# Heads of two attention layers go through memory to the output projection's rows, in place of turns on TensorE

## The chip, the cores and the metric

The kernel runs on one core of a Trainium2 chip. The metric is the device time of one execution in microseconds. The core has TensorE (PE in the rows, its weight loads PEld), VectorE (DVE), ScalarE (ACT), GpSimd (POOL) and SyncE (SP, which here issues DMAs); each runs its own instructions in program order and waits on semaphores. TensorE writes to PSUM, and GpSimd reads and writes SBUF only.

## What is computed

Eight sequences of 512 tokens, 256 wide, pass through eight residual layers in float32: attention with decay, routed experts, attention with rotary positions (here "rope"), routed experts, causal attention, routed experts with capacity, attention with rotary positions on latent keys and values (here "latent"), routed experts. The two layers of the change share one function. Cut to what matters, the reference has:

```
qkv = (x @ Wqkv).reshape(b, l, 3, H, DH)          # rope; H = 16 heads of DH = 16
q = q * cos + rotate_half(q) * sin                 # the same for k
scores = jnp.einsum('bqhd,bkhd->bhqk', q, k) * scale
attn = jax.nn.softmax(scores, axis=-1)
out = jnp.einsum('bhqk,bkhd->bqhd', attn, v)
return out.reshape(b, l, d) @ Wo
```

The latent layer takes `x` itself as queries and keys and values through a width of 128, with biases.

## The kernel before

`mha_pairs` builds both layers. It goes through NB = 8 sequences ("batches" here). A batch has STEPS = 32 steps `u`. At each step TensorE issues `exp_scores` (two matmuls of 16 wide heads into one of three PSUM slots `scores`, for ScalarE's exponential of 128x1024) and `max_scores` for 16 steps later (two matmuls into another slot, for VectorE's maximum, `maxima`). A slot is given again once ScalarE or VectorE has emptied it, in one fixed order (`place`, `wait_slot`). Every second step has `value_sums`: four matmuls that add a key tile's probabilities times values into PSUM `out_heads`. `Vaug` holds 16 value columns and 16 columns of ones per head, so of the 32 rows of a head's result rows 0 to 15 are the sums and row 16 is the total by which they are divided. Eight steps finish a group of four heads.

Everything else that TensorE does goes through one PSUM bank, `work` (`psM`), one use at a time, at the even steps that the table `USES` names: `xT` (turns of the normalised input), `k`, `q`, `v` (projections for the next batch), `OT` (four turns of a finished group of heads to token rows), `aT` (turns of the scaled rows back to columns, `attnT`), `Wo` (output projection). `OF_BATCH` says for which batch.

A group's way is: ScalarE copies it to SBUF (`take_heads`, `Osb`), `OT` turns it, VectorE takes reciprocals and scales (`normalise_heads`, `attn`), `aT` turns two groups, ScalarE copies to `attnT`, `Wo` multiplies, VectorE adds to `X` and takes its statistics (`add_out`). GpSimd normalises inputs two batches ahead and computes the rotation of keys and queries (`cosines`, `rotary_sum`, `high_part`, `low_part`). SyncE writes these as parts to memory (`write_parts`), loads them back half a batch at a time (`load_half`), and does the same with the maxima (`write_rows`, `load_rows`). It issues in program order; a wait there holds all that stands behind.

After the last batch come the uses of `END_USES`, and then the next layer begins on all engines.

## Time and profile before

| | us |
|---|---|
| three runs, median (lowest to highest) | 2863.63 (2855.62 to 2877.01) |
| profiled execution, its own time | 2863.38 |
| its span, first to last instruction | 2861.7 |
| rope layer, first exponential's scores to last instruction | 971 to 1428 |
| latent layer, the same | 2138 to 2586 |

Busy shares of the whole span are 81% for TensorE, 68% VectorE, 54% ScalarE, 32% GpSimd. They mix eight layers; the rows below are of single batches. Times in rows count from the start of the span.

### The profile page before, as it was taken

Reading aid. Unit: us, or ns where it says so; the run is one execution under the profiler, and the core shown is the slowest. Engines: PE = TensorE matmul, PEld = TensorE weight load, DVE = VectorE, ACT = ScalarE, POOL = GpSimd, SP = SyncE. Lnnn points to the kernel's source line nnn. Section 1 sums busy time; section 2 is a strip of 40 time slices with the busy share of each in tenths; the row PEclk is TensorE's granted clock in tenths of the full one; section 3 lists DMA queues with packets and bytes.
Section 4 is the critical chain, followed back from the end, with each engine's and each line's share of the span. In section 5 each row is a group of like instructions: output and inputs, shape, how many; then the busy total and the mean of one; then the engine's idle time right before and its main releaser. Section 6 shows DMA issues by size and latency. Waiting matters only on the chain. (4 is left out here: it accounts for less than half of the span.)

```text
span 2861.7 us, 40653 instructions
## 1 busy us (share of the span) xinstructions
PE 2307.3 (81%) x13550; PEld 1157.4 (40%) x13550; DVE 1942.2 (68%) x4549; ACT 1535.9 (54%) x2426; POOL 913.9 (32%) x851
## 2 busy tenths in 40 slices
PE   4799999999666699999757678379848999984698
PEld 2334444443444233333246456246512333323465
DVE  5788878787544888888563354577568888864343
ACT  2377767677523477777652333255417777772122
POOL 0232223330034253544024300345406545413211
PEclk7799999999878799999978899589959999995799
DMA  7566555651145212121026200456342121204242
GB/s 241 177 190 179 179 182 176 200 173 46 54 152 167 62 52 63 52 63 55 16 93 186 78 1 1 166 195 222 122 125 63 51 68 52 63 24 149 94 147 75
DMA packets 193507, 318.32 MB, mean 111 GB/s; under 512 B 29286, under 2 KB 155273, under 8 KB 188565
## 3 DMA queue, kind: packets, MB, share of 16 engines
q1 hardware_dynamic: 177764, 266.31, 30.1%
q0 software_dynamic: 15536, 49.41, 5.0%
q8 instruction: 111, 1.82, 0.3%
q14 instruction: 96, 0.78, 0.1%
HBM read 164.41 MB, written 151.59 MB: 110 GB/s over the span
## 5 line engine op out<-in xcount | busy, mean ns | idle before, releaser
L1816 DVE CUSTOM_DVE_ANT_0 decay_junk<-decay_scores_q,decay_corr 128x512 bf16<-128x512 f32 x512 | 338.6, 685 | 114.9 <-PE decay_scores_q L1553 113.2
L1733 ACT ACTIVATE decay_probs<-decay_scores_k 128x512 f32<-128x512 f32 x512 | 294.7, 597 | 193.2 <-PE decay_scores_k L1572 157.2
L2426 ACT ACTIVATE rope_probs<-rope_scores,rope_escale 128x1024 f32<-128x1024 f32 x256 | 282.8, 1116 | 131.3 <-PE rope_scores L2305 129.8
L2426 ACT ACTIVATE latent_probs<-latent_scores,latent_escale 128x1024 f32<-128x1024 f32 x256 | 281.8, 1116 | 129.5 <-PE latent_scores L2305 128.2
L2503 DVE TENSOR_REDUCE rope_mx<-rope_scores 128x2 f32<-128x1024 f32 x256 | 308.7, 1222 | 59.0 <-PE rope_scores L2292 57.6
L2503 DVE TENSOR_REDUCE latent_mx<-latent_scores 128x2 f32<-128x1024 f32 x256 | 307.6, 1221 | 49.1 <-PE latent_scores L2292 48.5
L1553 PE MATMUL decay_scores_q<-decay_KS,decay_QS 96*128 96x512 bf16 x512 | 205.8, 403 | 37.0 <-DVE decay_mx L1816 23.0
L1569 PE MATMUL decay_scores_k<-decay_QS,decay_KS 99*128 99x384 bf16 (+3 forms) x512 | 157.3, 308 | 14.4 <-DMA decay_QS<-decay_mT 6.5
L1597 PE MATMUL decay_out_heads<-decay_probs,decay_Vaug 128*32 128x512 f32 x1024 | 143.3, 633 | 0.8 <-DVE decay_probs L1828 0.8
L2318 PE MATMUL latent_out_heads<-latent_probs,latent_Vaug 128*32 128x512 f32 x1024 | 137.2, 608 | 6.7 <-ACT latent_Osb L2417 4.1
L2318 PE MATMUL rope_out_heads<-rope_probs,rope_Vaug 128*32 128x512 f32 x1024 | 136.4, 605 | 6.0 <-ACT rope_Osb L2417 4.1
L208 PE MATMUL experts_logits_results<-experts_we,experts_xT 128*128 x384 | 115.8, 431 | 16.0 <-issue 6.2
L2292 PE MATMUL latent_scores<-latent_KS,latent_QS 48*128 48x512 f16 x512 | 101.9, 396 | 33.1 <-ACT latent_probs L2426 19.1
L1569 PEld LDWEIGHTS decay_scores_k<-decay_QS,decay_KS 99*128 99x128 bf16 x512 | 49.5, 97 | 178.6 <-issue 88.7
L2292 PE MATMUL rope_scores<-rope_KS,rope_QS 48*128 48x512 f16 x512 | 101.5, 395 | 20.1 <-DVE rope_mx L2503 7.9
L348 DVE TENSOR_TENSOR experts_y<-experts_logits_results,experts_be 128x256 f32<-128x256 f32 x96 | 39.7, 424 | 109.3 <-PE experts_logits_results L208 73.7
L2127 POOL TENSOR_TENSOR rope_fc<-rope_f,rope_tab 128x512 f32<-128x512 f32 x28 | 35.8, 1277 | 236.2 <-DVE rope_sh L2495 236.2
L2305 PE MATMUL latent_scores<-latent_QS,latent_KS 50*128 50x512 f16 x512 | 99.8, 389 | 12.2 <-DVE latent_mx L2503 11.6
L58 POOL DMA_INDIRECT dispatched<-experts_XN,experts_slot x64 | 62.7, 979 | 145.1 <-DVE experts_slot L337 100.2
L765 ACT ACTIVATE experts4x_hT<-experts4x_inner 128x512 f16<-128x512 f32 x64 | 38.2, 597 | 126.8 <-PE experts4x_inner L669 126.8
L2305 PE MATMUL rope_scores<-rope_QS,rope_KS 50*128 50x512 f16 x512 | 99.3, 387 | 8.6 <-DVE rope_mx L2503 8.0
L1572 PE MATMUL decay_scores_k<-decay_QS,decay_KS 99*128 99x256 bf16 (+2 forms) x384 | 105.4, 275 | 0.0
(455 smaller groups left out, 5135.3 us busy)
## 6 DMA issues: line engine op xcount, KB each, us to landing
decay_KS<-decay_parts_dram SPq DMA_DIRECT2D x64, 384.0 KB
decay_QS<-decay_parts_dram SPq DMA_DIRECT2D x64, 384.0 KB
decay_parts_dram<-decay_parts SPq DMA_DIRECT2D x56, 384.0 KB, 3.1
experts3x_w<-in_w_dram SPq DMA_DIRECT2D x16, 1024.0 KB, 11.1
weight_parts<-experts3x_w SPq DMA_DIRECT2D x8, 2048.0 KB, 7.5
experts4x_w<-weight_parts SPq DMA_DIRECT2D x8, 2048.0 KB, 8.0
decay_parts_dram<-decay_parts SPq DMA_DIRECT2D x56, 256.0 KB, 3.2
experts_xin<-dispatched SPq DMA_DIRECT2D x96, 128.0 KB
```

The lines of the kernel that those rows point to most:

```text
L208: last = pe.matmul(psL[:, n % 2, 0:D], xT[:, n % 2, c, :], we[:, c, bass.ds(at, D)], start=(c == 0), stop=(c == 1))
L1553: pe.matmul(psA[:, A_BANK[k], :], QS[0:96, 0, c, hh, qt * P:(qt + 1) * P], KS[0:96, NV - 1, c, hh, :], start=True, stop=True).then_inc(a_r ...
L1569: last = pe.matmul(psB[:, s % 2, 0:end], KS[:, 1, c, hh, keys], QS[:, 0, c, hh, 0:end], start=True, stop=True)
L1572: last = pe.matmul(psB[:, s % 2, end:S], KS[:, 0, c, hh, keys], QS[:, 1, c, hh, end:S], start=True, stop=True)
L1597: last = pe.matmul(psO[32 * h:32 * h + 32, :], Vaug[:, b % 2, kt, 4 * grp + h, :], probs[:, (b * 16 + kk) % PSLOTS, h, :], start=(kt == 0) ...
L1733: act.activation(probs[:, (b * 16 + kk) % PSLOTS, h, :], psB[:, s % 2, :], ACT.Exp, scale=scale).then_inc(exp_done, 1)
L1816: dve.tensor_tensor_reduce(junk[:, a % 2, :], psA[:, A_BANK[k], :], corr[:, qt, :], 1.0, -3.0e38, ALU.mult, ALU.max, mx[:, grp % 2, qt, h: ...
L2292: last = pe.matmul(psS[:, slot_of("top", n), y, :], QS[rows, nb % 2, c, l, qt * P:(qt + 1) * P], KS[rows, nb % 2, c, l, :], start=True, st ...
L2305: last = pe.matmul(psS[:, slot_of("exp", b * STEPS + u), y, :], KS[rows, b % 2, c, l, kt * P:(kt + 1) * P], QS[rows, b % 2, c, l, :], star ...
L2318: last = pe.matmul(psO[32 * h:32 * h + 32, :], Vaug[:, b % 2, kt, 4 * grp + h, :], probs[:, kk % 2, h, :], start=(kt == 0), stop=(kt == 3))
L2426: act.activation(probs[:, kk % 2, 2 * (u % 2):2 * (u % 2) + 2, :], psS[:, slot_of("exp", n), :, :], ACT.Exp, scale=escale[:, 0:1]).then_in ...
L2503: dve.tensor_reduce(mx[:, grp % 2, :, hp, qt], psS[:, slot_of("top", n), :, :], AX.X, ALU.max).then_inc(a_done, 1)
```

## The change

The turns of heads (`OT`, `aT`), `normalise_heads` and the copies to `attnT` go. A finished group is copied to one of two `Osb` halves, and SyncE writes it to memory (256 KB). When two groups are there, SyncE loads the 8 heads' sums into 128 rows of `heads` (the layout that `attnT` has) and their totals, spread over 128x32, into `total`. VectorE takes the reciprocal (`invert_totals`, at u = 25 and u = 9 of the next batch), SyncE writes it (16 KB) and loads it back with each head's row repeated over 16 rows (`shares`, 256 KB), and GpSimd multiplies heads by shares into `attnT` (`scale_heads`, at u = 28 and u = 12 of the next batch). `Wo` waits for that and moves to u = 20 and 22; `v0` and `v1` move to u = 6 and 10.

```diff
-    USES = [(0, "k0"), (2, "q0"), (4, "OT3"), (6, "aT1"), (8, "Wo0"), (10, "Wo1"), (12, "OT0"), (14, "k1"), (16, "q1"),
-            (18, "v0"), (20, "OT1"), (22, "aT0"), (24, "v1"), (26, "xT0"), (28, "OT2"), (30, "xT1")]
+    USES = [(0, "k0"), (2, "q0"), (6, "v0"), (10, "v1"), (14, "k1"), (16, "q1"), (20, "Wo0"), (22, "Wo1"), (26, "xT0"),
+            (30, "xT1")]
-    END_USES = [(n, NB - 1) for n in ("OT3", "aT1", "Wo0", "Wo1")]
+    END_USES = [(n, NB - 1) for n in ("Wo0", "Wo1")]
+    INVERT_AT, SCALE_AT = (25, 9), (28, 12)
...
+            def write_heads(nb, grp):
+                n = nb * 4 + grp
+                sp.wait_ge(o_taken, n + 1)
+                sp.dma_start(headscr[n], Osb[:, n % 2, :]).then_inc(heads_written[n % 2], 16)
+            def load_heads(nb, c):
+                n = nb * 2 + c
+                for i in range(2):
+                    sp.wait_ge(heads_written[i], 16 * (n + 1))
+                if n >= 2:
+                    sp.wait_ge(heads_scaled, n - 1)
+                rows = headscr[2 * n:2 * n + 2].rearrange("g (h e) t -> (g h) e t", e=32)
+                sp.dma_start(total[:, :], rows[:, 16, :].rearrange("h (j i) -> h j i", i=32)).then_inc(total_loaded, 16)
+                sp.dma_start(heads[:, c, :], rows[:, 0:16, :]).then_inc(heads_loaded[c], 16)
+            def write_shares(nb, c):
+                n = nb * 2 + c
+                sp.wait_ge(rec_done, n + 1)
+                sp.dma_start(recscr[n].rearrange("h (j i) -> (h j) i", i=32), rec[:, :]).then_inc(rec_written, 16)
+            def load_shares(nb, c):
+                n = nb * 2 + c
+                sp.wait_ge(rec_written, 16 * (n + 1))
+                sp.dma_start(shares[:, c, :], recscr[n].unsqueeze(1).to_broadcast([8, 16, S])).then_inc(shares_loaded[c], 16)
...
-                elif kind == "OT":
-                    pe.wait_ge(o_taken, nb * 4 + (n + 1))
...
-                elif kind == "aT":
...
+                    if kind == "Wo":
+                        pe.wait_ge(heads_scaled, 2 * nb + 2)
...
-                act.copy(Osb[:, :], psO[:, :]).then_inc(o_taken, 1)
+                if n >= 2:
+                    act.wait_ge(heads_written[n % 2], 16 * (n // 2))
+                act.copy(Osb[:, n % 2, :], psO[:, :]).then_inc(o_taken, 1)
...
+            def invert_totals(nb, c):
+                n = nb * 2 + c
+                dve.wait_ge(total_loaded, 16 * (n + 1))
+                if n:
+                    dve.wait_ge(rec_written, 16 * n)
+                dve.reciprocal(rec[:, :], total[:, :]).then_inc(rec_done, 1)
...
+            def scale_heads(nb, c):
+                n = nb * 2 + c
+                pool.wait_ge(heads_loaded[c], 16 * (nb + 1))
+                pool.wait_ge(shares_loaded[c], 16 * (nb + 1))
+                if nb:
+                    pool.wait_ge(m_ready, turn["Wo1", nb - 1] + 1)
+                pool.tensor_tensor(attnT[:, c, :], heads[:, c, :], shares[:, c, :], ALU.mult).then_inc(heads_scaled, 1)
```

The order of the instructions moves at three places. On TensorE, in a middle batch of the rope layer, from the second output product on, before (u = 10 to 13; L2305 are scores for exponentials, L2292 for maxima, L2318 value sums, L2269 a turn):

```order
L2278 MATMUL rope_work<-rope_wo,rope_attnT 128x256 x4
L2305 MATMUL rope_scores<-rope_QS,rope_KS 128x512 x2
L2292 MATMUL rope_scores<-rope_KS,rope_QS 128x512 x2
L2318 MATMUL rope_out_heads<-rope_probs,rope_Vaug 32x512 x4
L2305 MATMUL rope_scores<-rope_QS,rope_KS 128x512 x2
L2292 MATMUL rope_scores<-rope_KS,rope_QS 128x512 x2
L2269 MATMUL rope_work<-ident_sb,rope_Osb 128x128 x4
L2305 MATMUL rope_scores<-rope_QS,rope_KS 128x512 x2
L2292 MATMUL rope_scores<-rope_KS,rope_QS 128x512 x2
```

and changed (u = 22 to 25; the same kinds are L2354, L2341, L2367):

```order
L2327 MATMUL rope_work<-rope_wo,rope_attnT 128x256 x4
L2354 MATMUL rope_scores<-rope_QS,rope_KS 128x512 x2
L2341 MATMUL rope_scores<-rope_KS,rope_QS 128x512 x2
L2367 MATMUL rope_out_heads<-rope_probs,rope_Vaug 32x512 x4
L2354 MATMUL rope_scores<-rope_QS,rope_KS 128x512 x2
L2341 MATMUL rope_scores<-rope_KS,rope_QS 128x512 x2
L2354 MATMUL rope_scores<-rope_QS,rope_KS 128x512 x2
L2341 MATMUL rope_scores<-rope_KS,rope_QS 128x512 x2
L2367 MATMUL rope_out_heads<-rope_probs,rope_Vaug 32x512 x4
```

The pair behind the output product has no use of the work bank any more.

On SyncE, rope layer, from the first parts of the next batch (L2192) to the load of its first half (L2203), with the maxima's write and load (L2210, L2219), before:

```order
L2192 DMA rope_parts_dram<-rope_parts 128x2x512
L2192 DMA rope_parts_dram<-rope_parts 128x512
L2210 DMA rope_tops_dram<-rope_mpT 4x32x32
L2192 DMA rope_parts_dram<-rope_parts 128x2x512
L2192 DMA rope_parts_dram<-rope_parts 128x512
L2219 DMA rope_QS<-rope_tops_dram 2x1024 x2
L2203 DMA rope_KS<-rope_parts_dram 48x2048 x2
L2203 DMA rope_QS<-rope_parts_dram 48x2048 x2
```

and changed, from the same parts on (L2200) to the same load of the half (L2211), with the shares (L2251, L2257) and a group (L2234):

```order
L2200 DMA rope_parts_dram<-rope_parts 128x2x512
L2200 DMA rope_parts_dram<-rope_parts 128x512
L2200 DMA rope_parts_dram<-rope_parts 128x2x512
L2200 DMA rope_parts_dram<-rope_parts 128x512
L2218 DMA rope_tops_dram<-rope_mpT 4x32x32
L2251 DMA rope_shares_dram<-rope_rec 128x32
L2227 DMA rope_QS<-rope_tops_dram 2x1024 x2
L2257 DMA rope_shares<-rope_shares_dram 128x1x512
L2234 DMA rope_heads_dram<-rope_Osb 128x512
L2211 DMA rope_KS<-rope_parts_dram 48x2048 x2
L2211 DMA rope_QS<-rope_parts_dram 48x2048 x2
```

The maxima's write stands behind both parts now; the shares' write and load and a group's write stand ahead of the load of the half.

At the end of the rope layer TensorE has, before, the last value sums (L2318), two turns (L2269, L2272) and the output products (L2278):

```order
L2305 MATMUL rope_scores<-rope_QS,rope_KS 128x512 x4
L2318 MATMUL rope_out_heads<-rope_probs,rope_Vaug 32x512 x8
L2269 MATMUL rope_work<-ident_sb,rope_Osb 128x128 x4
L2272 MATMUL rope_work<-ident_sb,rope_attn 128x128 x4
L2278 MATMUL rope_work<-rope_wo,rope_attnT 128x256 x8
```

In their place SyncE has, changed, ahead of the output products, the last group's write, the loads of totals and heads, and the shares' write and load:

```order
L2234 DMA rope_heads_dram<-rope_Osb 128x512
L2244 DMA rope_total<-rope_heads_dram 128x1x32
L2245 DMA rope_heads<-rope_heads_dram 128x1x512
L2251 DMA rope_shares_dram<-rope_rec 128x32
L2257 DMA rope_shares<-rope_shares_dram 128x1x512
```

Five transfers, four of them one after the other, replace the turns there.

## Rows read from the trace of the kernel before

**Rows 1.** Windows view, rope: length, busy PE, PEld, DVE, ACT, POOL, clock, DMA.

```profile
1083.00:1139.00 56.00, 53.96 (x332) 18.89 (x332) 48.13 (x72) 41.70 (x46) 26.99 (x24) 1.00 0.23 58
```

**Rows 2.** Timeline, TensorE, rope: start, us, line, names, count, [idle before].

```profile
1150.74 0.39 PE L2305 MATMUL rope_scores<-rope_QS,rope_KS 50*128 50x512 f16 x2
...
1151.38 0.66 PE L2269 MATMUL rope_work<-ident_sb,rope_Osb 128*128 128x128 f32 x4
1151.97 0.39 PE L2305 MATMUL rope_scores<-rope_QS,rope_KS 50*128 50x512 f16 x2
...
1153.72 0.39 PE L2305 MATMUL rope_scores<-rope_QS,rope_KS 50*128 50x512 f16 x2
...
1156.70 0.39 PE L2305 MATMUL rope_scores<-rope_QS,rope_KS 50*128 50x512 f16 x2
...
1160.70 0.39 PE L2305 MATMUL rope_scores<-rope_QS,rope_KS 50*128 50x512 f16 x2
...
1164.70 0.39 PE L2305 MATMUL rope_scores<-rope_QS,rope_KS 50*128 50x512 f16 x2
...
1166.79 0.39 PE L2305 MATMUL rope_scores<-rope_QS,rope_KS 50*128 50x512 f16 x2 [0.89 <-DVE rope_mx L2503]
...
1168.32 0.39 PE L2305 MATMUL rope_scores<-rope_QS,rope_KS 50*128 50x512 f16 x2
```

**Rows 3.** Timeline, TensorE, rope layer, first pairs of the last batch.

```profile
1370.10 0.39 PE L2305 MATMUL rope_scores<-rope_QS,rope_KS 50*128 50x512 f16 x2
...
1371.76 0.39 PE L2292 MATMUL rope_scores<-rope_KS,rope_QS 48*128 48x512 f16 x2 [0.84 <-ACT rope_probs L2426]
...
1373.08 0.39 PE L2305 MATMUL rope_scores<-rope_QS,rope_KS 50*128 50x512 f16 x2
...
1376.26 0.39 PE L2305 MATMUL rope_scores<-rope_QS,rope_KS 50*128 50x512 f16 x2
```

**Rows 4.** Timeline, ScalarE, the same stretch.

```profile
1370.59 2.12 ACT L2426 ACTIVATE rope_probs<-rope_scores,rope_escale 128x1024 f32<-128x1024 f32 x2 [0.86 <-PE rope_scores L2305]
```

**Rows 5.** Timeline, VectorE, rope layer, the first output product's sum.

```profile
1159.37 0.65 DVE L2537 TENSOR_TENSOR X<-X,rope_work 128x512 f32<-128x512 f32 x1
```

**Rows 6.** Timeline, GpSimd, latent layer.

```profile
2320.53 1.26 POOL L2135 TENSOR_TENSOR latent_fc<-latent_fc,latent_sh 128x512 f32<-128x512 f32 x1
```

**Rows 7.** Timeline, VectorE, latent layer, the same moment.

```profile
2320.68 1.15 DVE L2514 SCALAR_TENSOR_TENSOR latent_mp<-latent_mx,latent_mp 128x16 f16<-128x16 f32 x1
```

**Rows 8.** Timeline, GpSimd, rope layer, first and last of the second half's rotations.

```profile
1175.46 1.29 POOL L2127 TENSOR_TENSOR rope_fc<-rope_f,rope_tab 128x512 f32<-128x512 f32 x1 [9.71 <-DVE rope_sh L2495]
...
1185.94 1.16 POOL L2148 TENSOR_TENSOR rope_parts<-rope_fc,rope_parts 128x512 f16<-128x512 f32 x1
```

**Rows 9.** Timeline, ScalarE, end of the rope layer.

```profile
1417.62 0.59 ACT L2417 COPY rope_Osb<-rope_out_heads 128x512 f32<-128x512 f32 x1 [1.19 <-PE rope_out_heads L2318]
```

**Rows 10.** Timeline, TensorE, end of the rope layer.

```profile
1421.12 1.99 PE L2278 MATMUL rope_work<-rope_wo,rope_attnT 128*128 128x256 f32 x8 [0.68 <-ACT rope_attnT L2388]
```

**Rows 11.** Timeline, SyncE's DMA issues, rope layer: write of tops, load of tops.

```profile
1145.09 0.52 SPq L2210 DMA_DIRECT2D rope_tops_dram<-rope_mpT  x1
1147.02 0.52 SPq L2219 DMA_DIRECT2D rope_QS<-rope_tops_dram  x2
```

**Rows 12.** DMA issues: out<-in, queue, count, KB each, median us to landing.

```profile
rope_parts_dram<-rope_parts SPq DMA_DIRECT2D x32, 256.0 KB, 2.2
...
rope_KS<-rope_parts_dram SPq DMA_DIRECT2D x32, 192.0 KB, 3.3
...
experts_wg<-in_gate_a_dram SPq DMA_DIRECT2D x2, 256.0 KB, 2.7
```

**Rows 13.** Timeline, VectorE, after the rope layer: a reciprocal of 128x32.

```profile
1430.92 0.36 DVE L351 RECIPROCAL X<-X 128x32 f32<-128x32 f32 x1 [3.04 <-ACT X L235]
```

**Rows 14.** Windows view, after the rope layer (columns as in rows 1).

```profile
1430.00:1435.00 5.00, 1.22 (x6) 1.25 (x7) 0.57 (x2) 3.05 (x7) 0.92 (x2) 0.53 0.95 351
```

**Rows 15.** Tile view, rope_work: count, ns min/median/max, first and last start.

```profile
L2278 PE MATMUL rope_work<-rope_wv,rope_xnT x128: 379/379/767, 938.1 to 1359.2; 128*128 128x256 f32 x128
```

More of the change, by code:

```diff
@@ L2093, in mha_pairs @@
         rec_done, bns_done, agg_done = sem("rec_done"), sem("bns_done"), sem("agg_done")
+        heads_written = [sem(f"heads_written{i}") for i in range(2)]
+        heads_loaded = [sem(f"heads_loaded{c}") for c in range(2)]
+        total_loaded, rec_written = sem("total_loaded"), sem("rec_written")
+        shares_loaded = [sem(f"shares_loaded{c}") for c in range(2)]
+        heads_scaled = sem("heads_scaled")
         tiles = {"wq": wq, "wk": wk, "wv": wv, "wo": wo, "tab": tab}
@@ L2233, in _ @@
                 load_rows(b, 1)
+                if b:
+                    write_heads(b - 1, 3)
+                    load_heads(b - 1, 1)
                 if more:
                     write_parts(b + 1, 0)
+                    write_parts(b + 1, 1)
                 write_rows(b, 2)
-                if more:
-                    write_parts(b + 1, 1)
+                if b:
+                    write_shares(b - 1, 1)
                 load_rows(b, 2)
+                if b:
+                    load_shares(b - 1, 1)
+                write_heads(b, 0)
                 if more:
@@ L2243, in _ @@
                 load_rows(b, 3)
+                write_heads(b, 1)
                 if more:
                     write_parts(b + 1, 2)
+                load_heads(b, 0)
+                if more:
                     write_parts(b + 1, 3)
@@ L2249, in _ @@
                     load_rows(b + 1, 0)
+                write_shares(b, 0)
+                write_heads(b, 2)
+                load_shares(b, 0)
+            write_heads(NB - 1, 3)
+            load_heads(NB - 1, 1)
+            write_shares(NB - 1, 1)
+            load_shares(NB - 1, 1)
         @block.tensor
@@ L2386, in take @@
                                     psM[:, :].rearrange("p (t h d) -> p t h d", t=2, d=16))
-                else:
-                    ins_ = act.copy(attnT[:, n, :], psM[:, :])
                 ins_.then_inc(m_taken, 1)
@@ L2433, in _ @@
                     for name, nb in uses_at(b, u - 1) if u else uses_at(b - 1, STEPS - 1):
-                        if name[:2] not in TURNED_BY_DVE:
+                        if name[:2] != "Wo":
                             take(name, nb)
             take_heads(NB - 1, 3)
-            take("aT1", NB - 1)
         @block.vector
@@ L2616, in _ @@
                             add_bias(b + 2)
+                    if b and u == SCALE_AT[1]:
+                        scale_heads(b - 1, 1)
+                    if u == SCALE_AT[0]:
+                        scale_heads(b, 0)
                     if b + 1 < NB and u in ROTATE_AT:
```

44 lines of the change are left out of this document (20 added, 24 removed).

## The prediction

> **What bounds the kernel now.** The change touches the loops over eight batches of the rope and the latent layer, and what follows them, so I read the stretch of one batch first, then the order of its instructions, then the layer's end. The windows view says that TensorE is busy 53.96 of 56 us in a middle batch of the rope layer, VectorE 48.13, ScalarE 41.70, GpSimd half [rows 1]. Read alone, that makes TensorE the bound and every turn taken from it a gain. The timeline of the double steps says otherwise. A batch has 32 steps, 16 pairs; each pair issues two score pairs to be exponentiated, two to be maximised, one set of value sums, and at its even step one use of the work bank. Reading from one first score matmul to the next gives a pair's length. A pair that carries a product (keys, queries, values, output) takes 1160.70 - 1156.70 = 4.00 us; a pair that carries a turn of heads takes 1153.72 - 1150.74 = 2.98 [rows 2]. Now a pair that carries nothing, early in the last batch: 1373.08 - 1370.10 = 2.98, too [rows 3]. There TensorE waits 0.84 us for ScalarE's exponential: the exponential starts 0.49 us after the score matmul [rows 4], the second maximum's matmul waits until it has left the scores' slot (1371.76), and behind that, in order, come the value sums and the next pair, 1.32 us later [rows 3]. That ring of 2.98 us is the bound of every light pair; a turn (0.59 us of the queue: 1151.38 to 1151.97) lies inside the wait. Heavy pairs are bound by TensorE, light ones by the ring.
>
> One light pair is longer: the one behind the two output products, 1168.32 - 1164.70 = 3.62, with a wait of 0.89 for VectorE [rows 2]. VectorE's adding and statistics of the two products start at 1159.37 [rows 5], and the maximum queued behind them frees the slot only at 1166.79, 7.42 us later.
>
> **The change part by part.** The sum is made against the profiled execution, 2863.38 us (span 2861.7), which is the median of the three runs, 2863.63, within 0.01%.
>
> The turns. Per batch four turns of the heads and two of the attention rows leave TensorE. All six sit in light pairs. Emptied pairs cost 2.98 [rows 3], so the removal is worth 0, although TensorE's busy time falls by 6 x 0.59 = 3.5 us a batch. The two ScalarE copies and four VectorE scalings that go with them lie beside the ring also: 0. If the ring were not there, they would be worth 3.5 us a batch (the first rival).
>
> The re-spread products. A batch still has eight heavy pairs in the rope layer and six in the latent layer. The values move from u = 18 and 24 to 6 and 10. This empties u = 18, a pair in which ScalarE's copy of a finished head group stands between the exponential and the value sums; such an empty pair takes 1376.26 - 1373.08 = 3.18 [rows 3], 0.20 more than another light pair. Seven batches, two layers: +2.8 us.
>
> The output products move from u = 8, 10 to u = 20, 22, both heavy before and after, and again followed by a light pair (u = 24). The same 7.42 us of VectorE follow them, so the 3.6 us pair moves with them: 0. What differs is GpSimd beside it. In the latent layer a tiny VectorE instruction of 128x16 took 1.15 us [rows 7] and ended when GpSimd's addition (2320.53 + 1.26 = 2321.79) did [rows 6]. Between u = 16 and 24 GpSimd runs its second pair of rotations back to back, 1175.46 to 1187.10 [rows 8], so the statistics' last copy at u = 21 can meet one of its instructions, and the pair at u = 24 grows by the rest of it. Bounds: -0.9 us a batch (the latent layer's present block goes away and none comes) to +1.28 (a whole GpSimd instruction). The phase is a matter of tenths; I take +0.3 for the six rope batches with a rotation in them, 0 for latent: +2.
>
> In the Trainium skill, SBUF — State Buffer (Who interferes with whom) gives the rule behind such a meeting: a VectorE instruction with two SBUF inputs, or in a two-port mode, and a GpSimd instruction shut each other out for a whole instruction, while one with a single SBUF input does not take part. By it the new reciprocal and the maxima are safe, and only the copy and the split of the maxima can be hit; row and rule agree at 1.15 us, and the sum stays as it is.
>
> The queue. SyncE gets, per batch, four writes of a head group (256 KB), two loads of totals, two of heads, two writes and two loads of shares. Most stand where SyncE waits anyway. Two are placed ahead of the load of the next batch's first half (keys and queries), and with the shares' write landing first, that load is issued about 2 us later than now. A small write holds its reader 1147.02 - 1145.09 = 1.93 us [rows 11]. TensorE needs the half at u = 16; adding the pairs and SyncE's steps, it lands about 29 us into the batch and is wanted at 28.3 (latent) to 29.1 (rope). I take 0, with bounds 0 and +1.0 us a batch, 12 batches.
>
> GpSimd's products (two a batch, 128x512, two SBUF inputs, as the rotation's first at 1.29 [rows 8]) are placed behind work it has finished well before the output products at u = 20. It waits there for the shares, and what is queued behind that wait is the rotation of u = 16, whose input comes later: 0. Cover gone, each would cost its own 1.3 us.
>
> The end of each layer. Here nothing hides anything. Now: the last copy of a head group ends at 1417.62 + 0.59 = 1418.21 [rows 9], and the first output product starts at 1421.12 [rows 10], 2.91 us later. Changed, a chain of single steps stands there: the write of the group, 2.2 as 256 KB of parts [rows 12]; the load of the totals (16 KB), which the trace lacks, bounded by 1.4 (a small write less its issue of 0.52 [rows 11]) and 3.3 (192 KB of keys), I take 2.2; the reciprocal 0.36 [rows 13]; the small write 1.93; the load of shares, 2.7 as 256 KB of gate weights (2.1 to 4.5); the product 1.29; some 0.3 of handovers. Together 11.0, so +8.1 (+6 to +11). The Trainium skill, DMA: Bandwidth & Descriptors (Anatomy of one DMA) puts a transfer at about 2.0 us plus its bytes at 436 GB/s; estimated by that page the four legs are 9.3 in place of my 9.0, and the end +8.4.
>
> TensorE is idle for those 11 us. Now it stops at the second product's end, and in the window from 1430 the granted clock is 0.53 [rows 14], mostly the lower of its two levels; so the two output products (1.99 each at full speed [rows 10]) will mostly run at 1.2 GHz, where a matmul of that line takes 767 ns and not 379 [rows 15]: +4.0. Bound below: 0, if the clock holds. The next layer starts at the lower level now as well, so it only moves. One layer's end: +12.1; two: +24.2 (12 to 30).
>
> The last batch. Its output products leave the half with maxima (two pairs from 4.00 to 2.98: -2.0) for the half without, where TensorE has less to do and two products of 1.99 [rows 10] add about +2.4, as part of them lies beside ScalarE's exponentials: 0.
>
> Sum: 24.2 + 2.8 + 2.0 = 29.0, so 2863.4 + 29.0 = 2892 us.
>
> **The rivals.** First, TensorE is the bound after all, and the turns come off: 3.5 us x 14 batches = -49, less the ends, +24: 2838. For it: 53.96 of 56 us [rows 1]. In the Trainium skill, Perfetto Trace Analysis (Identifying the Most-Contended Engine) one improves the engine with the highest occupancy, which is this rival, though the same section warns that TensorE's matmul share misleads. Against it: the empty pairs of 2.98 [rows 3]. It decides if an emptied pair falls under 2.5 us. This is the way to faster.
>
> Second, the queue: the half or the rows land late, and TensorE waits at u = 16 in every batch. At 1 to 2 us a batch this is +12 to +24 on top: 2904 to 2916. For it: my landing and need differ by less than 1 us; against it: most of the transfers' time is receipt, and the latent layer's u = 16 pair is empty, with 0.8 us of slack.
>
> Third, the clock holds at the end and the legs are short: +12 for the two ends, 2880; this is the lower part of the forecast. Fourth, GpSimd's product waits for shares so long that the output products wait at u = 20: over 2920; the shares have some 8 us of slack, so it is unlikely. That the turns are not removed can be excluded from the code.
>
> **How the numbers follow.** The forecast and its lower part 0.73, the first rival 0.08, the second 0.15, the fourth 0.04. About 1% (29 us) is what a measurement of this kernel can tell from no change. The forecast lies on that bound: 0.32 of it above, 0.41 within. Second and fourth: 0.17 above, 0.02 within. First: 0.04 faster, 0.04 within. So faster 0.04, within 0.47, slower 0.49. The range reaches from a clock that holds, short legs and no collision (2873) to ends at their upper bound with collisions in every rope batch and part of the queue's wait (2911).
>
> **What the profile of the changed kernel would show.** Emptied pairs at 2.98 to 3.2 us; TensorE's share in the loop down to about 0.89 with the batch still at 57 us; ScalarE's exponential named by TensorE's waits. The pair at u = 24 between 3.2 and 4.7. From the last copy of heads to the first output product some 11 us per layer, the products at about 3.9 us each. The forecast is wrong if batches are shorter than 55 us in the rope layer, or if TensorE is seen waiting for a DMA at u = 16.

## The result, and the profile after

The changed kernel takes 2898.36 us (median of ten, 2890.29 to 2904.30) where the kernel before took 2863.25 on the same chip (ten, 2855.62 to 2880.03): a ratio of 1.0118, interval 1.0097 to 1.0139. Forecast were 2892 within 2873 to 2911. The profiled execution of the changed kernel took 2906.88 us, 43.5 more than that of before, 8.5 above its own median; it splits as follows, each piece read from the start of one matmul or copy to the start of another; the 3.8 us between the last two rows are alike in both kernels.

| piece, before to after, us | rope | latent | forecast for both |
|---|---|---|---|
| seven batches (first scores to first scores) | 399.1 to 399.6 | 389.8 to 406.7 | +4.8 |
| last batch, to its last scores | 43.7 to 46.3 | 43.7 to 46.3 | 0 |
| last copy's start to the last output product's last matmul | 7.9 to 19.0 | 7.9 to 18.7 | +24.2 |
| sum of differences | +14.2 | +30.3 | +29.0 |

So the ends came about as forecast (+22.0). The rope loop lost 0.5 us where the sum had 3.4, and the latent loop 17 us where it had 1.4.

**The ring.** The windows view of the changed kernel, a rope batch and then most of the latent loop (columns as in rows 1):

```profile
1084.00:1140.00 56.00, 49.81 (x308) 16.12 (x300) 46.28 (x66) 39.32 (x44) 29.52 (x26) 1.00 0.33 97
2168.00:2540.00 372.00, 313.60 (x1962) 99.01 (x1960) 304.06 (x415) 259.17 (x273) 215.12 (x200) 0.97 0.33 94
```

TensorE is busy 49.81 of 56 us in the rope loop (53.96 before, [rows 1]) and a batch still lasts 57 us. The timeline of TensorE shows why, at a pair that lost its turn:

```profile
1150.02 0.39 PE L2354 MATMUL rope_scores<-rope_QS,rope_KS 50*128 50x512 f16 x2
...
1151.68 0.39 PE L2341 MATMUL rope_scores<-rope_KS,rope_QS 48*128 48x512 f16 x2 [0.84 <-ACT rope_probs L2476]
...
1153.00 0.39 PE L2354 MATMUL rope_scores<-rope_QS,rope_KS 50*128 50x512 f16 x2
```

1153.00 - 1150.02 = 2.98, the length of such a pair with a turn [rows 2], and the wait is for the exponential, 0.84, as in the empty pair of before [rows 3].

**The latent loop.** The second row above has a granted clock of 0.97; the same stretch of before had 1.00:

```profile
2163.00:2540.00 377.00, 344.64 (x2228) 118.42 (x2228) 332.77 (x481) 279.10 (x299) 193.35 (x180) 1.00 0.22 58
```

What TensorE's score matmuls waited for, in the waits view of before (total us, times, longest; the rows that differ most):

```profile
PE latent_scores L2305 <- DVE latent_mx L2503: 11.6, 14, 1.5
```

and of the changed kernel:

```profile
PE latent_scores L2354 <- DVE latent_mx L2552: 20.6, 16, 2.0
PE latent_scores L2341 <- DMA latent_QS<-latent_parts_dram: 8.0, 6, 2.4
PE rope_scores L2341 <- DMA rope_QS<-rope_parts_dram: 1.6, 4, 0.6
```

The two last are the half that lands late at u = 16. The first has two places. In each of six batches one wait, of 1.6 to 2.0, is in the pair behind the output products (u = 24). In five of them another, of 1.5 to 1.65, comes at u = 19, 4 us behind the late half: VectorE, held up by the late scores, has the split of the maxima and a shuffle for the rotation still to do before the next maximum frees a slot. So a late half costs twice. Timeline of the changed kernel, TensorE at all three places, then VectorE's shuffle ahead of the wait at u = 19:

```profile
2254.70 0.39 PE L2354 MATMUL latent_scores<-latent_QS,latent_KS 50*128 50x512 f16 x2 [1.98 <-DVE latent_mx L2552]
...
2255.24 1.66 PE L2367 MATMUL latent_out_heads<-latent_probs,latent_Vaug 128*32 128x512 f32 x8
...
2296.17 0.39 PE L2341 MATMUL latent_scores<-latent_KS,latent_QS 48*128 48x512 f16 x2 [1.22 <-DMA latent_QS<-latent_parts_dram]
...
2300.17 0.39 PE L2354 MATMUL latent_scores<-latent_QS,latent_KS 50*128 50x512 f16 x2 [1.65 <-DVE latent_mx L2552]
...
2354.59 0.61 PE L2341 MATMUL latent_scores<-latent_KS,latent_QS 48*128 48x512 f16 x2 [2.42 <-DMA latent_QS<-latent_parts_dram]
...
2355.99 1.93 PE L2367 MATMUL latent_out_heads<-latent_probs,latent_Vaug 128*32 128x512 f32 x8
```

```profile
2298.29 0.72 DVE L2544 STREAM_SHUFFLE latent_sh<-latent_f 128x512 f32<-128x512 f32 x1
```

And VectorE's copy of the statistics ahead of the wait at 2254.70, with the GpSimd instruction beside it:

```profile
2248.22 1.17 DVE L2593 COPY X<-latent_mv 128x4 f32<-128x4 f32 x1
...
2248.10 1.27 POOL L2143 TENSOR_TENSOR latent_fc<-latent_fc,latent_sh 128x512 f32<-128x512 f32 x1
```

Value sums that take 1.06 us elsewhere take 1.66 and 1.93 behind the waits of 1.98 and 2.42. The windows view cut there shows the clock:

```profile
2252.00:2255.60 3.60, 1.62 (x16) 0.43 (x16) 3.50 (x8) 1.70 (x3) 0.00 (x0) 1.00 0.32 109
2255.60:2259.00 3.40, 3.40 (x18) 0.98 (x12) 3.10 (x7) 2.11 (x3) 0.00 (x0) 0.50 0.26 74
2354.60:2358.00 3.40, 3.40 (x16) 0.60 (x18) 2.69 (x7) 1.11 (x1) 0.26 (x1) 0.50 0.00 0
```

The granted clock is 0.50 (1.2 GHz) in the stretch behind the wait. Apart from one in the first latent batch, which the kernel before has too, there are eight such falls in the seven latent batches, each with a wait of 1.6 to 2.4 us just ahead of it: five behind the output products, three behind the late half. Two more are in each last batch, behind waits of 2.0 us for the copy of a head group. The kernel before has none between the first batch of the latent loop and its end.

**The layer's end.** Timeline of the changed kernel, end of the rope layer (ScalarE, SyncE's issues, VectorE, GpSimd, TensorE):

```profile
1419.90 0.59 ACT L2467 COPY rope_Osb<-rope_out_heads 128x512 f32<-128x512 f32 x1 [1.19 <-PE rope_out_heads L2367]
1420.51 0.32 SPq L2234 DMA_DIRECT2D rope_heads_dram<-rope_Osb  x1
1422.57 0.60 SPq L2244 DMA_DIRECT2D rope_total<-rope_heads_dram  x1
...
1424.69 0.35 DVE L2576 RECIPROCAL rope_rec<-rope_total 128x32 f32<-128x32 f32 x1 [15.83 <-DMA rope_total<-rope_heads_dram]
1425.07 0.32 SPq L2251 DMA_DIRECT2D rope_shares_dram<-rope_rec  x1
1427.68 0.58 SPq L2257 DMA_DIRECT2D rope_shares<-rope_shares_dram  x1
1431.34 1.26 POOL L2664 TENSOR_TENSOR rope_attnT<-rope_heads,rope_shares 128x512 f32<-128x512 f32 x1 [13.99 <-DMA rope_shares<-rope_shares_dram]
1432.75 3.75 PE L2327 MATMUL rope_work<-rope_wo,rope_attnT 128*128 128x256 f32 x8 [12.92 <-POOL rope_attnT L2664]
...
1437.28 1.99 PE L2327 MATMUL rope_work<-rope_wo,rope_attnT 128*128 128x256 f32 x8 [0.78 <-DVE X L2585]
```

From the copy's end, 1420.49, to the first output product, 1432.75, are 12.26 us; before they were 2.91 [rows 9, 10]. The legs: write of the group 2.06, totals 2.12, reciprocal 0.35, small write 2.61, shares 3.66, product 1.26. The load of shares is the longest: its packets ran for 1.86 us, those of the group's write, as many bytes, for 0.83. The first product runs at the lower level (3.75), the second at the upper (1.99).

### The profile page after: what moved, and what is told of

It reads as the page before. It is cut to its first block and busy times, and to the rows that moved or that the text cites. A ratio compares the mean times of both kernels' runs of the same rounds, so it can differ in the third digit from the quotient of the medians.

```text
span 2905.1 us, 40103 instructions
## 1 busy us (share of the span) xinstructions
PE 2264.0 (78%) x13166; PEld 1121.1 (39%) x13166; DVE 1913.1 (66%) x4453; ACT 1516.2 (52%) x2394; POOL 954.0 (33%) x883
## 5 line engine op out<-in xcount | busy, mean ns | idle before, releaser
L2341 PE MATMUL latent_scores<-latent_KS,latent_QS 48*128 48x512 f16 x512 | 105.5, 410 | 56.4 <-ACT latent_probs L2476 39.3
L2367 PE MATMUL latent_out_heads<-latent_probs,latent_Vaug 128*32 128x512 f32 x1024 | 144.3, 637 | 6.5 <-ACT latent_Osb L2467 4.0
L2367 PE MATMUL rope_out_heads<-rope_probs,rope_Vaug 128*32 128x512 f32 x1024 | 137.7, 610 | 6.5 <-ACT rope_Osb L2467 4.0
L2341 PE MATMUL rope_scores<-rope_KS,rope_QS 48*128 48x512 f16 x512 | 101.6, 395 | 49.7 <-ACT rope_probs L2476 38.8
L2354 PE MATMUL latent_scores<-latent_QS,latent_KS 50*128 50x512 f16 x512 | 102.8, 402 | 21.1 <-DVE latent_mx L2552 20.6
L2354 PE MATMUL rope_scores<-rope_QS,rope_KS 50*128 50x512 f16 x512 | 99.2, 388 | 8.9 <-DVE rope_mx L2552 8.7
L1828 DVE COPY_PREDICATED decay_probs<-decay_later,decay_scores_q 128x512 f32<-128x512 uint32 x128 | 93.2, 728 | 12.1 <-ACT decay_scores_q L1737 12.1
```

What stands on the lines that cost most here:

```text
L2341: last = pe.matmul(psS[:, slot_of("top", n), y, :], QS[rows, nb % 2, c, l, qt * P:(qt + 1) * P], KS[rows, nb % 2, c, l, :], start=True, st ...
L2354: last = pe.matmul(psS[:, slot_of("exp", b * STEPS + u), y, :], KS[rows, b % 2, c, l, kt * P:(kt + 1) * P], QS[rows, b % 2, c, l, :], star ...
L2367: last = pe.matmul(psO[32 * h:32 * h + 32, :], Vaug[:, b % 2, kt, 4 * grp + h, :], probs[:, kk % 2, h, :], start=(kt == 0), stop=(kt == 3))
```

## The experiments

The theory after this reading: the turns were worth nothing in the ring; the ends cost what their chain lasts; and the loop loses time at u = 16 (late half), behind the output products (a wait that a turn used to fill), and in the clock that falls behind such waits. The rivals: TensorE is the bound, and something else takes the gain; or one of the three alone explains the loop. Ratios are to the kernel before on the same chip, each with its 95% interval; the changed kernel has 1.0118.

**The turns out of the kernel before.**

```diff
-    USES = [(0, "k0"), (2, "q0"), (4, "OT3"), (6, "aT1"), (8, "Wo0"), (10, "Wo1"), (12, "OT0"), ...
+    USES = [(0, "k0"), (2, "q0"), (8, "Wo0"), (10, "Wo1"), (14, "k1"), (16, "q1"),
+            (18, "v0"), (24, "v1"), (26, "xT0"), (30, "xT1")]
```

> The kernel before, with the turns of heads (OT, aT), their scalings and their copies to attnT taken out of the loop over the batches; only the last batch's end keeps them. It leaves out that the heads' results of all other groups reach the output (zeros stand there). My theory, the ring: the six emptied pairs stay at 2.98 us (3.18 where a head group is copied), the loop keeps its length within 1 us a batch, and the time is 2863 within 12 us; TensorE's busy time in a rope batch falls from 54 to about 50 of 56 us. Rival, TensorE is the bound: emptied pairs of 2.4 us, 3.5 us less a batch, about 2815 to 2820. Third, the granted clock falls inside the loop once TensorE waits more: the time rises by 5 to 15 us though work has gone.

2858.52 us, ratio 0.9988 (0.9967 to 1.0009). TensorE is busy 50.08 of 56 us in a rope batch, and five of the last six rope batches ahead of the final one last 56.69 to 56.88 us, against 56.72 to 56.92 before: the turns are worth nothing there. The sixth lasts 58.7, and four of six in the latent loop 57.0 to 57.1 instead of 55.5 to 55.7. Timeline and windows there:

```profile
2210.97 0.39 PE L2306 MATMUL latent_scores<-latent_QS,latent_KS 50*128 50x512 f16 x2 [2.07 <-DVE latent_mx L2505]
...
2211.51 1.94 PE L2319 MATMUL latent_out_heads<-latent_probs,latent_Vaug 128*32 128x512 f32 x8
```

```profile
2207.20:2211.60 4.40, 2.33 (x22) 0.53 (x24) 4.30 (x9) 2.42 (x3) 4.40 (x6) 0.99 0.68 161
2211.60:2215.00 3.40, 3.40 (x13) 0.74 (x14) 2.12 (x3) 1.83 (x2) 2.58 (x2) 0.51 0.25 46
```

This is the pair behind the output products. With the turn of 0.59 us in it the longest such wait was 1.5 and the pair 4.2 us long; without it the wait is 2.1, the pair still 4.2 us where the clock holds. Six latent batches have such a wait of 1.9 to 2.1; behind four the clock falls, and these are the batches of 57.1, so one fall costs 57.1 - 55.5 = 1.6 us. The ring theory holds. The third theory's mechanism is seen in the latent loop (443.4 us from first scores to last copy, 437.3 before), but its number is not: the time didn't rise. A few us in one loop can't be seen in the time of one execution: the layers ahead of the rope layer, which none of the edits here touches, last 958 to 971 us in the profiled executions of these kernels.

**The half first.**

```diff
                 write_rows(b, 2)
+                load_rows(b, 2)
+                if more:
+                    load_half(b + 1, 0)
                 if b:
                     write_shares(b - 1, 1)
-                load_rows(b, 2)
...
                 write_heads(b, 0)
-                if more:
-                    load_half(b + 1, 0)
                 write_rows(b, 3)
```

> The changed kernel, with SyncE's loads of the next batch's first half issued right behind the load of the maxima, ahead of the shares' write and load and of the group's write. Theory, the late half: the waits of 0.8 to 2.4 us at u = 16 go, the rope loop loses 2 to 3 us and the latent loop 6 to 9, together 2888 to 2891 where the changed kernel takes 2898. Rival, the half isn't what makes the latent batches longer (the copy that GpSimd blocks and the clock do): the waits go, the pairs before them or the clock take the time back, and the time stays at 2898 within 3.

2897.81 us (four executions), ratio 1.0134 (1.0087 to 1.0181): the rival's number. The waits for the DMA are gone from the waits view, but others have grown:

```profile
PE latent_scores L2353 <- DVE latent_mx L2551: 19.0, 16, 2.4
PE rope_scores L2353 <- DVE rope_mx L2551: 15.0, 12, 2.4
```

For the rope loop that was 8.7 in the changed kernel. The new waits are behind the output products (u = 25), and the clock falls there, three times in the rope batches and, apart from the first, three times in the latent ones. The seven rope batches take 407.7 us for 399.6, the latent ones 396.8 for 406.7. What takes the time back is in VectorE's rows: with the half early, its copies of the statistics meet GpSimd's rotation in the rope layer too, where they took 0.17 each in the changed kernel:

```profile
1237.73 1.30 DVE L2592 COPY X<-rope_mv 128x4 f32<-128x4 f32 x1
...
1237.73 1.27 POOL L2140 TENSOR_TENSOR rope_sh<-rope_sh,rope_tab 128x512 f32<-128x512 f32 x1
```

Eight of the twelve copies in the middle rope batches take 0.59 to 1.30, and nine of those in the latent ones 0.59 to 1.16. So the late half alone doesn't explain the loop.

**No last legs.**

```diff
-            write_heads(NB - 1, 3)
-            load_heads(NB - 1, 1)
-            write_shares(NB - 1, 1)
-            load_shares(NB - 1, 1)
...
-                        pe.wait_ge(heads_scaled, 2 * nb + 2)
+                        pe.wait_ge(heads_scaled, min(2 * nb + 2, 2 * NB - 1))
...
-            invert_totals(NB - 1, 1)
...
-            scale_heads(NB - 1, 1)
```

> The changed kernel without the last two groups' way at each layer's end: no write of the last two, no load, reciprocal, shares or product for them. The last batch's output products wait for the first two groups alone and take an older batch's numbers for the others, so half of the last batch's heads are wrong. Theory: the chain of transfers at the end costs its full length, 12.85 us from the last copy's start to the first output product, and the half-speed first product 1.8; without it a layer ends 13 to 15 us sooner and the time is 2868 to 2872. Rival, something else is late behind it (the next layer's inputs, the sums on VectorE): less than 9 us a layer, 2880 or more.

2861.26 us, ratio 1.0007 (0.9985 to 1.0028), 1.1% or 32 us below the changed kernel. The end of the rope layer, TensorE:

```profile
1409.87 1.07 PE L2364 MATMUL rope_out_heads<-rope_probs,rope_Vaug 128*32 128x512 f32 x8 [1.06 <-ACT rope_probs L2473]
1410.86 1.99 PE L2324 MATMUL rope_work<-rope_wo,rope_attnT 128*128 128x256 f32 x8
1413.63 1.99 PE L2324 MATMUL rope_work<-rope_wo,rope_attnT 128*128 128x256 f32 x8 [0.78 <-DVE X L2582]
```

The product follows the value sums at once, and both run at the upper level; from the last copy's start to the last matmul it is 4.3 us in both layers, 14.5 to 14.7 less than in the changed kernel. Two of them are 29 us. The time came out some 7 us under the theory's range, and the 3 us between 29 and 32 are within the intervals. The chain's full length is on the path, and nothing else is late behind it.

**Idle turns.**

```diff
+    USES = [(0, "k0"), (2, "q0"), (4, "id0"), (6, "v0"), (8, "id1"), (10, "v1"), (12, "id2"), (14, "k1"), (16, "q1"),
+            (18, "id3"), (20, "Wo0"), (22, "Wo1"), (24, "id4"), (26, "xT0"), (28, "id5"), (30, "xT1")]
...
+                elif kind == "id":
+                    for t in range(4):
+                        last = pe.transpose(psM[:, t * P:(t + 1) * P], ident[:, :], ident[:, :])
```

> The changed kernel with six idle uses of the work bank in each batch, four turns of the identity each, at light steps (u = 4, 8, 12, 18, 24, 28), emptied by a copy of one column on ScalarE. All of the result is still computed. Theory, the ring: the light pairs stay at 2.98 to 3.2 us and the turns cost nothing. If, besides, the latent loop's low-clock stretches come from TensorE's lighter load, they vanish here and the time falls by 5 to 10 us, to 2888 to 2893; if they come from the waits for the half at u = 16, they stay and the time is 2898 within 3. Rival, turns cost TensorE's time: +3.5 us a batch, 2940 to 2955.

2887.03 us, ratio 1.0087 (1.0057 to 1.0116): 24 turns more in every batch, and by the medians 9 us less than the changed kernel, though the intervals overlap. Latent loop, windows and waits:

```profile
2168.00:2540.00 372.00, 335.93 (x2170) 114.67 (x2170) 313.59 (x432) 268.40 (x320) 213.79 (x198) 1.00 0.34 98
```

```profile
PE latent_scores L2357 <- DVE latent_mx L2557: 14.6, 16, 1.1
...
PE latent_scores L2344 <- DMA latent_QS<-latent_parts_dram: 7.9, 6, 2.3
```

The longest wait behind the products is 1.1 in place of 2.0, and the clock is 1.00; from first scores to last copy the latent loop takes 442.3 us for 456.8. The waits for the half stay. Over the executions of each kernel the mean granted clock is 0.900 to 0.903 here, 0.896 to 0.901 in the changed kernel.

**No copy.**

```diff
-                    dve.bn_aggr(mv[:, t, :], st[:, t, :]).then_inc(agg_done, 1)
-                dve.wait_ge(agg_done, nb * 4 + (2 * j + 2))
-                dve.tensor_copy(MV[:, i:i + 2, :], mv[:, :, :])
+                    dve.bn_aggr(MV[:, i + t, :], st[:, t, :]).then_inc(agg_done, 1)
```

> The changed kernel, in which the statistics of the output sums are written straight to their place, without the copy that GpSimd's instructions can hold for up to 1.17 us. All of the result is computed. Theory, the clock: the pairs at u = 24 lose some 0.4 us in the rope layer and 0.4 to 1.5 in the latent one, 6 to 9 us in all, but the granted clock still falls inside the latent loop, so the time is 2889 to 2894 where the changed kernel takes 2896 to 2898. Rival, the meetings of VectorE and GpSimd are what makes the latent loop longer: the latent loop comes back to 440 us, and the time to 2880 or less.

2881.30 us (four executions), ratio 1.0099 (1.0069 to 1.0129): between the two expectations by the median (the profiled execution's latent loop is 441.4 us, with two falls left in the seven batches), and by the interval not apart from the changed kernel's 1.0118. The pairs at u = 24 tell more: they last 3.03 us in all twelve middle batches (3.38 and 3.75 to 4.96 in the changed kernel), so without the copy the waits behind the output products are down to 0.89. What is left are the late half's waits (6.6 us in the latent layer, the longest 2.5) and those at u = 19 behind them; both falls are there.

**All three edits, and the late half with the two others.** The first takes the earlier half, the idle turns and no copy; the second differs from it only in that the half's load, and the maxima's load ahead of it, stand where the change put them.

> The changed kernel with the load of the half ahead of the shares, the statistics without the copy, and the six idle uses of the work bank. All of the result is computed. Theory: with the idle turns the clock stays at its upper level in both loops, and then the late half's waits show as time, so that both loops come back to those of the kernel before, 446 and 436 us within 2; what is left is the two layer ends, 12 us each beside before, and the time is 24 us above before, within 4: 2881 to 2889 on this chip; against the kernel with the idle turns alone it is some 6 us less if that took 2887. Rival, the loops stay 4 us a layer longer, since GpSimd's products and the groups' transfers disturb them in another way: 2886 to 2892.

> The changed kernel with the idle turns and without the copy, but with the load of the half where the change has it, behind the shares. All of the result is computed. It differs from the kernel with all three edits in the place of that load alone. Theory: with the clock held, the waits for the half at u = 16 are time: 0.5 to 1.5 us in most batches, 6 to 12 us in all, so 1.005 to 1.007 of the kernel before, where all three gave 1.003. Rival: the half's waits lie beside waits that would come anyway (the second edit alone moved nothing): within 2 us of all three, 1.0025 to 1.0035.

All three: 2869.30 us, ratio 1.0030 (1.0013 to 1.0047). With the half late: 2886.09 us (five executions), ratio 1.0071 (1.0047 to 1.0095), at the upper end of its theory. All three bring the rope batches to 56.36 us, and no wait for the half is left. In the latent layer these remain, of which the first is the same in every kernel here:

```profile
PE latent_scores L2343 <- DVE latent_mx L2556: 7.9, 14, 1.2
...
PE latent_scores L2356 <- DVE latent_mx L2556: 5.2, 14, 0.7
```

With the half late, the longest wait for it is 2.8 us, and the clock falls behind it in spite of the idle turns:

```profile
2511.72 0.61 PE L2344 MATMUL latent_scores<-latent_KS,latent_QS 48*128 48x512 f16 x2 [2.79 <-DMA latent_QS<-latent_parts_dram]
```

```profile
2511.60:2515.00 3.40, 3.29 (x16) 0.52 (x18) 2.57 (x7) 1.11 (x1) 0.14 (x1) 0.50 0.00 0
```

So the place of these loads is worth 0.41%, 12 us, once nothing else takes it back; the two intervals touch, and the profiled loops, 6 and 14 us longer with the half late, point the same way. In the expectation for all three, the time came out 14 us lower than said. Half of that is in the loops (443.1 and 431.8 from first scores to last copy, 446 and 436 expected): the copy's removal was counted too low, as the next pair of runs shows. Where the other half is isn't shown.

**Better than both.** The kernel before without the copy, and with the second output product at u = 14, a heavy pair behind it:

```diff
-    USES = [..., (8, "Wo0"), (10, "Wo1"), (12, "OT0"), (14, "k1"), (16, "q1"), (18, "v0"), ...
+    USES = [..., (8, "Wo0"), (10, "k1"), (12, "OT0"), (14, "Wo1"), (16, "q1"), (18, "v0"), ...
```

> The kernel before, in which the statistics of the output sums are written straight to their place, without the copy. Theory: the pair behind the output products falls from 3.62 to some 3.3 us in the rope layer and from 4.2 to 3.3 in the latent one, 2 and 6 us over seven batches, time 8 us below before. Rival, the pair is held by the sums and the statistics themselves: the same time within 3 us.

> As the last, with the second output product moved to u = 14, behind which a heavy pair comes (u = 16; in the latent layer the first values go there from u = 18), and the second half's keys moved to u = 10. Theory: VectorE's sums and statistics then lie beside TensorE's own work, no pair is longer than 4.1 us, the light pair at u = 12 falls to 2.98, and the time is 12 to 16 us below before. Rival: VectorE's shifted copies of the next half's keys at u = 16 and 18 meet the second product's statistics, the wait moves to u = 18 or 20, and the time is that of the kernel without the copy alone.

Without the copy 2849.82 us, ratio 0.9967 (0.9952 to 0.9981); spread as well, 2845.83 us, 0.9962 (0.9946 to 0.9978). Rope batches go from 56.91 to 56.31 and 56.16 us, latent ones from 55.5 to some 54.9 and 54.44; the longest waits behind the products fall from 1.5 to 0.9. The second step is seen in the batches; the times don't tell it from the first, and its theory's 12 to 16 us weren't reached (11). Without the copy alone, the profiled execution, the slowest of its ten, lost in the last batches much of what the loops had gained: the clock fell there, and they took 47.5 and 46.0 us to their last scores for 43.7 before. Against the kernel without the copy, the one with all three edits is 0.63% slower, 18 us: that is the change's price with its loops mended. The rest of the change's 1.18%, 0.55% or 16 us, is what its loops had lost.

**Four idle turns at six steps of the last batch**, added to the last kernel:

> The kernel before without the copy and with the second output product at u = 14, and four idle turns at six steps of the last batch, where TensorE's work runs thin. All of the result is computed. Theory: the low-clock stretch in the last batch (some 4 us in each layer) goes, each layer ends 1 to 2 us sooner, and the time is 2 to 4 us below the kernel without them. Rival: the last batch is bound by ScalarE's exponentials, and the time stays within 1 us.

2846.36 us, ratio 0.9939 (0.9918 to 0.9960), where the kernel without these turns had 0.9962 (0.9946 to 0.9978): the times don't tell theory from rival. In the profiled executions the clock holds in the last batches now, and from first scores to last copy they take 48.0 us in both layers as against 48.7, less than the theory's 1 to 2 us. In the rope layer the clock then fell at the first of the end's output products (3.60 in place of 1.99).

**The end filled.** In the kernel with all three edits, 76 and then 112 idle turns ahead of the end's output products:

```diff
+            pe.wait_ge(m_taken, turn["Wo0", NB - 1])
+            for t in range(112):
+                pe.transpose(psM[:, t % 4 * P:(t % 4 + 1) * P], ident[:, :], ident[:, :])
```

> The kernel with the earlier half, no copy and the idle turns, and 76 more idle turns at each layer's end, where TensorE waits some 12 us for the last groups' way through memory. All of the result is computed. Theory: TensorE stays at its upper level, the first output product takes 1.99 us and not 3.75, and each layer ends 1.8 us sooner: 3 to 4 us below the kernel without them, 2865 to 2867, and the two legs of 9 to 10 us beside before remain. Rival: the level falls all the same, or the turns last longer than the wait and hold the product: 2869 or more. Second rival: the next layer's first instructions gain too, 8 us or more.

> As the kernel with the filled end, with 112 idle turns in place of 76: those took 8.5 us and left TensorE idle for another 5 us, and the first product still took 3.75 us. All of the result is computed. Theory: 112 turns of 0.112 us last 12.6 us of the 13.8, the level holds, both output products take 1.99 us, and each layer ends 1.8 to 3.6 us sooner than in the kernel without the turns (one or both of its products ran at half speed), 4 to 7 us in all: 1.000 to 1.001 of the kernel before, where it was 1.003. Rival: the level falls without the wait, and the products stay at 3.75 us.

76 turns: 2870.22 us, ratio 1.0020 (0.9998 to 1.0043), no answer, since they ended 5.3 us early, as the timeline of the rope layer's end shows:

```profile
1410.07 8.52 PE L2405 MATMUL rope_work<-ident_sb 128*128 128x128 f32 x76
1423.90 3.75 PE L2329 MATMUL rope_work<-rope_wo,rope_attnT 128*128 128x256 f32 x8 [5.32 <-POOL rope_attnT L2669]
1428.43 3.78 PE L2329 MATMUL rope_work<-rope_wo,rope_attnT 128*128 128x256 f32 x8 [0.78 <-DVE X L2592]
```

112 turns: 2866.02 us, ratio 1.0002 (0.9985 to 1.0019), the theory's number:

```profile
1408.23 12.45 PE L2405 MATMUL rope_work<-ident_sb 128*128 128x128 f32 x112
1422.12 1.97 PE L2329 MATMUL rope_work<-rope_wo,rope_attnT 128*128 128x256 f32 x8 [1.44 <-POOL rope_attnT L2669]
1424.86 1.99 PE L2329 MATMUL rope_work<-rope_wo,rope_attnT 128*128 128x256 f32 x8 [0.78 <-DVE X L2592]
```

Both products are at the upper level in both layers, and 0.28% (8 us) goes against the kernel without the turns, the intervals overlapping a little. There three of the four products of the profiled execution ran at half speed; from the last copy to the last matmul the ends are 2.3 and 2.0 us shorter with the turns, which accounts for 4 us. Whether the next layers gain as well isn't shown.

## Why the prediction was right, and where it was not

The time lies within the range, 6 us above the forecast. Its parts are not all right, and the prediction's own sign of being wrong came: TensorE is seen waiting for a DMA at u = 16, in six latent and four rope batches.

*The turns, 0:* right, for the reason given. Emptied pairs stayed at 2.98, and the turns taken out of the kernel before moved it by -0.12% (within -0.33 to +0.09). The first rival, 2838, is excluded.

*The layer ends, +24.2:* right as a sum (+22.0), with two sizes off that cancel. The legs were 9.35 us more than before where 8.1 were said: the load of shares took 3.66 (2.7 taken, bounds 2.1 to 4.5) and the small write 2.61 (1.93 taken). The four transfers measured 2.06 + 2.12 + 2.61 + 3.66 = 10.45 where the rows gave 9.0. The Trainium skill, DMA: Bandwidth & Descriptors (Anatomy of one DMA), gives a fixed 2.0 us plus the bytes at 436 GB/s for a transfer that GpSimd issues. The estimate of 9.3 by that page took this for SyncE's transfers, and came out low here too. The clock cost 1.76 and not 4.0, since only the first product ran at the lower level in that execution; in others both did, as in the rows of the filled end above.

*The re-spread and the collisions in the rope layer, +1.4 and +2.0:* too high by 3; its seven batches grew by 0.5 us in all, and its pairs behind the products are of 3.4 us (3.62 before, [rows 2]), with no block by GpSimd. That is a matter of phase, as the prediction said: with the half early the blocks came in the rope layer as well.

*The queue, 0:* this step failed. The half was said to land 29 us into the batch and to be wanted at 28.3 to 29.1; it landed 29.3 to 31.0 us into the latent batches, 0.8 to 2.4 us late. By the prediction's own numbers, 29 and 28.3, it was late there, and the 0.8 us of slack in the empty pair didn't cover that: the wait came, then another at u = 19, and falls of the clock behind them. With the two other causes mended its place is worth 12 us, which is the second rival's lower end; moved alone it changed nothing. That rival had the mechanism and a chance of 0.15.

*The output products in the latent layer, 0:* this step failed too. The pair behind them is 3.75 us long where the clock holds, less than the 4.1 to 4.2 before, but its filling is gone: where a turn of 0.59 us had shortened the wait to 1.5, TensorE now stood still for 1.6 to 2.0. Behind five of the six waits the clock fell, and those pairs took 3.8 to 5.0; the run without the turns priced a fall at 1.6 us. The prediction asked what a turn costs and never what it prevents; it treated the granted clock only at the layer's end. Its bounds let VectorE's block by GpSimd vanish from the latent layer, and its sum took no new one there. The block came in two of six batches nearly in full: the copy took 1.17 us beside a GpSimd instruction of 1.27, against 0.17 alone, and the wait behind it was 1.98. In the Trainium skill, SBUF — State Buffer (Who interferes with whom), a VectorE copy in a two-port mode and a GpSimd instruction lock each other out of a shared pair of ports for a whole instruction. The trace agrees with that: the copy began 0.12 us after GpSimd's instruction and ended 0.02 us after it.

*The last batch, 0:* right only where the clock holds (44.1 us in both layers with all three edits and the end filled); in the profiled execution two falls made it 46.3. The third rival (2880) and the fourth didn't come: the ends cost 22 us, and the pair at u = 20, which would wait for the shares, lasts 4.0 us where the clock holds.

That such different failures end 6 us from the forecast is in part luck: in the profiled execution they add 15 us in the latent loop and 5 in the last batches, against which stand 2 us less at the ends and 3 us less in the rope loop; and that execution is 8.5 us above the median.

Still open: what decides whether a wait is followed by a fall. Outside the first latent batch, where in all kernels but one the clock fell behind waits of less than 1 us, every fall in the seven batches had a wait of 1.6 to 2.8 us at its start or just ahead of it. But the changed kernel also had waits of 1.5 to 1.65 without a fall, the kernel without turns two of 2.05 and 2.07, the kernel with the idle turns one of 2.27 for the half, and the kernel before waits of 2.0 and 2.1 in its last rope batch.

## What to carry to other kernels

Ask of work that lies in an engine's wait not only what it costs (here nothing) but what it does there: it shortens the stretch in which TensorE stands still, and taking it out let the granted clock fall. A chain of small transfers that costs nothing in the middle of a loop, once its place in the queue is right, costs its full length at a layer's end: count the ends and keep the short way there. In a queue in program order a new transfer belongs behind the one that the bounding engine waits for, if both can be issued; and a wait that is removed should be looked for again at the next place where the engines meet.

## What the runs showed of the hardware that was not expected

The granted clock fell to 0.50 in the middle of a loop in which TensorE is busy 84% of the time (313.60 of 372 us), behind single waits of 1.6 to 2.4 us. Idle turns that hold no data of the kernel held the level, and by the medians made the changed kernel 0.31% faster, 9 us, and the one without the copy 0.28% (1.0099 to 1.0071); each pair's intervals overlap, and both point the same way. A copy of 128x4 numbers on VectorE takes 0.17 us alone, and taking all 32 of them out of the kernel before was worth 10 us of 2860 (0.33%, 0.19 to 0.48). In the profiled execution of that kernel they took 8.5 us, 0.17 to 0.94 each, and stood ahead of a wait of TensorE's, on the path.
